# Time mixing with its row statistics on ScalarE, other banks and order, and channel mixing with earlier casts

## What was changed

In time mixing:

- The row statistics leave VectorE (`bn_stats`, `bn_aggr`) for two passes of ScalarE with a running sum (`means`, `deviations`); the inner rows `hn` leave VectorE for ScalarE (`inner_rows`). VectorE keeps small products (`scales`).
- Transposes use banks 6 and 7 in turn instead of 6 alone; the gates `r` use 6 and 7, and from the fifth on 4 to 7, instead of 4 and 5; the router's logits and ranks move to banks 4 and 5.
- The order of the engines' programs is changed: ranks a chunk's step later, the shifted rows of k and v on ScalarE ahead of the last four gates, the columns ahead of the step's exponential.
- The store of `x` and the load after it go by tiles of 128 rows instead of whole chunks.

In channel mixing, each weight cast is issued when the chunk's first bank is full, ahead of the eight scatters instead of behind them.

```diff
     def transposes(c):
         for tt in range(4):
-            out.append((("tr", c, tt), 6))
+            out.append((("tr", c, tt), 6 + tt % 2))
-    def gates(c, pair):
-        for j in range(2):
-            out.append((("r", c, 2 * pair + j), 4 + j))
+    def gate(c, i):
+        out.append((("r", c, i), 4 + (i + 2) % 4 if i >= 4 else 6 + i % 2))
...
             for q2 in range(8):
+                bk, nth = fill["cwk", q2, 0]
+                e.wait_ge(full[bk], nth + 1)
+                if q2 > 0 and n_moe < len(moe):
+                    ...  # the cast, e.dma_start(bw[...], w[...])
                 for j in range(8):
                     ...  # one scatter after bank 2 * j
-                if q2 > 0 and n_moe < len(moe):
-                    ...  # the cast
...
+            def means(c):
+                for tt in range(4):
+                    ...  # waits for the tile's load and for the last reader of hn
+                    e.activation(hn[tt][:], xc[c % 3][:, tt, :], AF.Identity,
+                                 accum_out=xsum[:, tt:tt + 1]).then_inc(a_seq, n.up())
+                ...
+                e.activation(nmean[:], xsum[:], AF.Copy, scale=-1.0 / E).then_inc(a_seq, n.up())
+            def deviations(c):
+                e.wait_ge(a_seq, n.n)
+                for tt in range(4):
+                    e.activation(hn[tt][:], xc[c % 3][:, tt, :], AF.Square, bias=nmean[:, tt:tt + 1],
+                                 accum_out=xvar[:, tt:tt + 1]).then_inc(a_seq, n.up())
+            def inner_rows(c):
+                e.wait_ge(nmh_ok, c + 1)
+                for tt in range(4):
+                    e.activation(hn[tt][:], xc[c % 3][:, tt, :], AF.Identity,
+                                 bias=nmh[:, tt:tt + 1], scale=hs[:, tt:tt + 1]).then_inc(hn_ok, 1)
...
             for c in range(N1):        # ScalarE
                 for i in range(8):
                     ...
+                    if more and i == 2:
+                        rstd(c + 1)
+                    if more and i == 3:
+                        columns(c + 1)
                     ...                # exponential, inverse
-                        if i == 1:
-                            rstd(c + 1)
-                        if i == 3:
-                            columns(c + 1)
-                            shifted(c + 1, "r")
+                    if more and i == 0:
+                        means(c + 1)
+                    if more and i == 1:
+                        deviations(c + 1)
+                    if more and i == 2:
+                        inner_rows(c + 1)
+                    if more and i == 3:
+                        shifted(c + 1, "r")
                     ...                # rows, gates 0 to 3 at i == 4 to 6, as before
-                        if i == 7:
-                            gates(c + 1, 2)
-                            gates(c + 1, 3)
-                            shifted(c + 1, "k")
-                            shifted(c + 1, "v")
+                    if more and i == 7:
+                        shifted(c + 1, "k")
+                        shifted(c + 1, "v")
+                        gate(c + 1, 4)
+                        gate(c + 1, 5)
+                        gate(c + 1, 6)
+                        gate(c + 1, 7)
...
-            def stats(c):              # VectorE
-                ...  # 8 bn_stats of 512 columns, 4 bn_aggr
-            def rows(c):
-                ...  # nmr, rat
-                for tt in range(4):
-                    e.tensor_scalar(hn[tt][:], xc[c % 3][:, tt, :], mv[:, tt, 0:1], hs[:, tt:tt + 1],
-                                    ALU.subtract, ALU.mult).then_inc(hn_ok, 1)
+            def scales(c):
+                e.wait_ge(rstd_ok, c + 1)
+                ...
+                e.tensor_tensor(nmh[:], nmean[:], hs[:], ALU.mult).then_inc(v_seq, n.up())
+                e.tensor_tensor(nmr[:], nmean[:], rs[:], ALU.mult).then_inc(v_seq, n.up())
+                e.wait_ge(v_seq, n.n)
+                e.tensor_tensor(rat[:, 4 * c:4 * c + 4], rs[:], ihs[:], ALU.mult).then_inc(nmh_ok, 1)
...
                     if c + 1 < N1:
-                        if i == 1:
-                            stats(c + 1)
                         if i == 2:
-                            rows(c + 1)
+                            scales(c + 1)
                         if i == 4:
                             mixed(c + 1, "r")
-                        if i == 5:
+                        if i == 6:
                             routes(c + 1)
                         if i == 7:
-                            ranks(c + 1)
                             mixed(c + 1, "k")
                             mixed(c + 1, "v")
```

More of the change, by code:

```diff
@@ L55, in bank_plan, with project @@
     wo = 0
-    def project(c, i):
-        out.append((("k", c, i), i % 2))
-        out.append((("v", c, i), 2 + i % 2))
+    def project(nm, c, i):
+        out.append(((nm, c, i), (0 if nm == "k" else 2) + i % 2))
     def transposes(c):
         for tt in range(4):
-            out.append((("tr", c, tt), 6))
-    def gates(c, pair):
-        for j in range(2):
-            out.append((("r", c, 2 * pair + j), 4 + j))
+            out.append((("tr", c, tt), 6 + tt % 2))
+    def gate(c, i):
+        out.append((("r", c, i), 4 + (i + 2) % 4 if i >= 4 else 6 + i % 2))
     def outputs(c, pair):
@@ L73, in bank_plan @@
     transposes(0)
-    out.append((("log", 0), 7))
+    out.append((("log", 0), 4))
     for c in range(N1):
+        more, later = c + 1 < N1, c > 0
         for i in range(8):
-            project(c, i)
+            project("k", c, i)
+            project("v", c, i)
             if c == 0 and i < 4:
[L79 to L84, removed]
-                if i == 3:
-                    transposes(c + 1)
-                if i == 4:
-                    out.append((("log", c + 1), 7))
-                if i == 5:
[L90 to L93, removed]
-                if i == 7:
-                    gates(c + 1, 2)
-                    gates(c + 1, 3)
+                gate(0, 2 * i)
+                gate(0, 2 * i + 1)
+            if i == 0 and later or i == 2 and not later:
+                out.append((("rank", c), 5))
+            if later and i == 2:
+                outputs(c - 1, 0)
+            if later and i == 3:
+                outputs(c - 1, 1)
+            if more and i == 3:
+                transposes(c + 1)
+            if later and i == 4:
+                outputs(c - 1, 2)
+            if later and i == 5:
+                outputs(c - 1, 3)
+            if more and i == 5:
+                gate(c + 1, 0)
+                gate(c + 1, 1)
+            if more and i == 6:
+                out.append((("log", c + 1), 4))
+            if more and i == 6:
+                gate(c + 1, 2)
+                gate(c + 1, 3)
+            if more and i == 7:
[3 more added lines that the diff above has]
+                gate(c + 1, 7)
     out.append((("count",), 7))
@@ L210, in build_nc @@
     bnst = small("bnst", [P, 4, 2, 6], F32)
-    mv = small("mv", [P, 4, 2], F32)
     ln1 = small("ln1", [P, 4], F32)
@@ L217, in build_nc @@
     nmr = small("nmr", [P, 4], F32)
+    nmh = small("nmh", [P, 4], F32)
+    nmean = small("nmean", [P, 4], F32)
+    xsum = small("xsum", [P, 4], F32)
+    xvar = small("xvar", [P, 4], F32)
     ng = [small(f"ng{i}", [P, 8], F32) for i in range(2)]
@@ L313, in build_nc @@
         x0_ld = [sem(f"x0_ld{i}") for i in range(4)]
-        x_ld = [sem(f"x_ld{i}") for i in range(3)]
-        x1_st = [sem(f"x1_st{i}") for i in range(3)]
+        x_ld = [[sem(f"x_ld{i}_{t}") for t in range(4)] for i in range(3)]
+        x1_st = [[sem(f"x1_st{i}_{t}") for t in range(4)] for i in range(3)]
         x2_ld = [[sem(f"x2_ld{i}_{t}") for t in range(2)] for i in range(2)]
@@ L321, in build_nc @@
         stats_ok, rstd_ok, hn_ok, xn_ok = (sem(n) for n in ("stats_ok", "rstd_ok", "hn_ok", "xn_ok"))
-        tb_ok, xm_ok = sem("tb_ok"), sem("xm_ok")
+        tb_ok, xm_ok, nmh_ok = sem("tb_ok"), sem("xm_ok"), sem("nmh_ok")
         ng_ok, den_ok, rec_ok, rk_ok = (sem(n) for n in ("ng_ok", "den_ok", "rec_ok", "rk_ok"))
@@ L388, in gpsimd_program @@
             for q2 in range(8):
+                bk, nth = fill["cwk", q2, 0]
+                e.wait_ge(full[bk], nth + 1)
+                if q2 > 0 and n_moe < len(moe):
+                    bw, w, ei = moe[n_moe]
+                    e.dma_start(bw[P * ei:P * (ei + 1), :],
+                                w[P * ei:P * (ei + 1), :]).then_inc(cast_moe, 16)
+                    n_moe += 1
                 for j in range(8):
@@ L458, in sync_program @@
             for c in range(1, 3):
-                e.dma_start(xc[c][:], rows3(x_in, c * C1, C1)).then_inc(x_ld[c], 16)
+                for tt in range(4):
+                    r0 = c * C1 + tt * P
+                    e.dma_start(xc[c][:, tt, :], x_in[r0:r0 + P, :]).then_inc(x_ld[c][tt], 16)
             for c in range(N1):
```

(171 more changed lines are left out.)

22 lines of the change are left out of this document (removed).

## What the kernel has to compute

```python
xn = layernorm(x)
# recurrent block on xn
h = ln(xn); h1 = time_shift(h)
xk, xv, xr = (h * m + h1 * (1 - m) for m in (mix_k, mix_v, mix_r))
k, v, r = xk @ Wk, xv @ Wv, xr @ Wr
s = xn + (sigmoid(r) * wkv(k, v, -exp(decay), first)) @ Wo   # time mixing
h = ln(s); h1 = time_shift(h)
kc = square(relu((h * m + h1 * (1 - m)) @ cWk))
s = s + sigmoid((h * n + h1 * (1 - n)) @ cWr) * (kc @ cWv)   # channel mixing
# experts on xn
logits = xn @ router; top 2 of 8, softmax
g = silu(sum of weight * gelu(xn @ w1[e]) @ w2[e])
return x + s * g
```

## Where the time went without the edit

| what | before |
|---|---|
| time, median of 3 (lowest to highest) | 3468.46 us (3437.75 to 3612.27) |
| time of the profiled execution | 3451.27 us |
| its span (slowest core; all cores) | 3449.7 us (3420.6 to 3449.7) |
| PE busy | 2763.0 us, 80% |
| DVE busy | 1418.0 us, 41% |
| ACT busy | 1071.3 us, 31% |
| POOL busy | 317.3 us, 9% |

### Its profile

The page is one execution under the profiler, slowest core; times in us unless marked ns, Lnnn a source line. Parts: engine busy times, 40 slices in busy tenths (PEclk is TensorE's granted clock), DMA queues, the critical chain, the costliest instruction groups (busy, mean ns, idle before and its releaser), DMA issues.

```text
span 3449.7 us, 47343 instructions; the slowest of 8 cores (3420.6 to 3449.7 us)
## 1 busy us (share of the span) xinstructions
PE 2763.0 (80%) x17507; PEld 1697.8 (49%) x17697; DVE 1418.0 (41%) x2516; ACT 1071.3 (31%) x1725; POOL 317.3 (9%) x335
## 2 busy tenths in 40 slices
PE   4676677777578888889999999999999999999600
PEld 1232222323245555556766766666666666666400
DVE  5778787887633333333443431111111111111277
ACT  4644555454323333333343321111111111111111
POOL 0000000000011111110000001111111111111241
PEclk9777776777889999999999999999999999999855
DMA  9997888786626657651001026336345353361499
GB/s 184 104 141 99 134 135 128 122 110 116 232 59 71 80 74 79 75 68 44 32 26 50 25 86 208 134 128 209 122 166 184 109 210 133 130 226 38 132 321 315
DMA packets 76479, 434.25 MB, mean 126 GB/s; under 512 B 15888, under 2 KB 16016, under 8 KB 67872
## 3 DMA queue, kind: packets, MB, share of 16 engines
q0 software_dynamic: 32672, 274.36, 40.3%
q1 hardware_dynamic: 43584, 156.85, 14.2%
HBM read 639.22 MB, written 165.22 MB: 233 GB/s over the span
## 4 chain that ended last, share of the span: by engine, by line
PE 60%; DMA 16%; DVE 12%; issue 9%; ACT 2%; DVEq 0%; SPq 0%; ACTq 0%; POOL 0%; POOLq 0%
PE ps L700 16%; PE ps L716 15%; PE ps L673 10%; PE ps L659 8%; DMA s_f<-x 8%; PE ps L572 5%; DMA y<-cx 3%; PE ps L539 2%; PE ps L638 2%; DMA x_f<-xc 1%; DMA Wr_s<-Wr 1%; DVE xm_k L986 1%; DVE xm_r L986 1%; DVE bnst L956 1%; DVE ngc L1007 1%
## 5 line engine op out<-in xcount | busy, mean ns | idle before, releaser
L659 PE MATMUL ps<-xk,cwk 128*128 128x256 bf16 x4096 | 466.6, 277 | 112.5 <-ACT rel L901 112.5
L700 PE MATMUL ps<-xT,w1s 128*128 128x256 bf16 x4992 | 554.2, 273 | 1.2 <-DVE xT L1333 1.2
L716 PE MATMUL ps<-w2s,he 128*128 128x512 bf16 x2418 | 534.5, 379 | 12.6 <-issue 10.5
L700 PEld LDWEIGHTS ps<-xT,w1s 128*128 128x128 bf16 x4992 | 489.9, 98 | 67.2 <-issue 1.3
L659 PEld LDWEIGHTS ps<-xk,cwk 128*128 128x128 bf16 x4096 | 405.6, 99 | 170.9 <-issue 115.2
L920 ACT ACTIVATE he<-ps 128x512 bf16<-128x512 f32 x312 | 186.3, 597 | 966.6 <-PE ps L700 966.6
L673 PE MATMUL ps<-cwv,kc 128*128 128x512 bf16 x2000 | 444.4, 379 | 2.5
L716 PEld LDWEIGHTS ps<-w2s,he 128*128 128x128 bf16 x2496 | 241.5, 98 | 293.3 <-issue 7.8
L673 PEld LDWEIGHTS ps<-cwv,kc 128*128 128x128 bf16 x2048 | 199.7, 98 | 237.9
L1344 DVE CAST yo<-ps 128x512 bf16<-128x512 f32 x156 | 96.9, 683 | 508.1 <-PE ps L716 508.1
L1217 DVE TENSOR_TENSOR kc<-rel 128x512 bf16<-128x512 f32 x256 | 173.6, 688 | 280.5 <-ACT rel L901 244.1
(11 more groups left out here) (190 smaller groups left out, 2628.5 us busy)
## 6 DMA issues: line engine op xcount, KB each, us to landing
bw<-w POOLq DMA_DIRECT2D x16, 4096.0 KB
ys<-yo SPq DMA_DIRECT2D x39, 512.0 KB, 3.9
x_f<-xc SPq DMA_DIRECT2D x8, 2048.0 KB, 7.2
x<-x_f SPq DMA_DIRECT2D x32, 512.0 KB, 3.8
s_f<-x SPq DMA_DIRECT2D x32, 512.0 KB, 4.3
cx<-x SPq DMA_DIRECT2D x32, 512.0 KB, 15.9
cs<-s_f SPq DMA_DIRECT2D x32, 512.0 KB, 18.8
y<-cx SPq DMA_DIRECT2D x32, 512.0 KB, 16.7
```

The costliest lines, as they stand in the source:

```text
L659: m = e.matmul(ps[bk][:, C2 * f:C2 * (f + 1)], cwk[j // 4][:, kk, col:col + P], xk2[:, kk, :], start=(kk == 0), stop=(kk == 7))
L700: m = e.matmul(ps[bk][:, 256 * f:256 * (f + 1)], w1s[i][:, j // 2, kk, col:col + P], xT[i][:, kk, :], start=(kk == 0), stop=(kk == 7))
L716: m = e.matmul(ps[4 + 2 * tt + nh][:], he[:, kk, P * tt:P * (tt + 1)], w2s[i][:, kk, 512 * nh:512 * (nh + 1)], start=(kk == 0), stop=(kk = ...
```

## A guess before measuring

In time mixing no single engine was the bound: VectorE was busiest, and TensorE, ScalarE and VectorE waited in turn. 3,468 us less 85 (time mixing) and 30 (channel mixing) gave about 3,353 us, expected 3,270 to 3,450.

## Measured

Run time went down by 3.2%.

The changed kernel takes 3340.10 us (median of 5 runs) beside 3440.78 us for the kernel before; the ratio is 0.968, with a 95% interval of 0.963 to 0.973, so it is faster by 3.2%.

A forecast was written before the change was run, and what follows sets the result against it.

The forecast's parts named there:

- The three waits counted at a third: Time mixing: waits for residual's banks (7.1 us), transpose bank copy (6.9) and shifted rows (6.0) overlap; about a third counted.
- Statistics off VectorE, 7.8 us per chunk, less 2 us on ScalarE: Time mixing: row statistics and inner rows leaving VectorE save 7.8 us per chunk; ScalarE's added passes mostly fit its waits.
- its 85 us for time mixing: Time mixing: 12 us saved in each of seven chunks, from VectorE's work and the waits, less 2 us for ScalarE.
- Casts of channel mixing, 30 us of 96: Channel mixing: chunks of 80 us become 64 without casts, 96 us over six; early casts counted at about a third.
- The fear that the load of the previous chunk's second tile would queue behind the whole cast: Channel mixing: that load queues behind the cast, holding statistics needed 14 us into the chunk; six chunks lose about 15 us.
- The prediction's slower side: Six channel-mixing chunks lose about 15 us more, time mixing gives back only 30 us: about 3,530 us; slower at 0.08.

## Afterwards

### Why the prediction came true, and where its terms were off

The time lay inside the range and 13 us from the predicted 3353 us; beside the kernel before, at 3440.78 us, the gain is 101 us, where 115 were predicted from 3468 us. That it came so close is luck: two terms of time mixing were wrong in opposite directions and met, and the term of channel mixing rests on a race that goes one way or the other.

- **Main cause.** TensorE, VectorE and ScalarE waited for each other around the gates of the next chunk, and the new banks and order took these waits away: gates that need not wait for the residual's banks, two banks for the transposes, and shifted rows of k and v ahead of the last gates. With the old banks and the old place of these gates put back alone, a chunk that no expert cast disturbs took 102 us instead of 82 to 84, time mixing 51 us more of the 88 us that it had gained, and the kernel 3372 to 3397 us.
- **The three waits counted at a third.** The prediction took some 6 of about 20 us per chunk, on the ground that the waits overlap each other. This is the step that failed: with the old banks and the old place of the last gates put back together, they cost 19 us. In the trace of the kernel before (core 4) they stand apart, in a chunk of 108 us: TensorE waits for the transposes' copies at 301 to 310 us and for the residual at 328 to 336 us, VectorE for the shifted rows at 359 to 364 us. What each is worth alone was not tested.
- **Statistics off VectorE, 7.8 us per chunk, less 2 us on ScalarE.** Right in size: with the statistics back on VectorE an undisturbed chunk took 89 us, 6 us more. ScalarE's three passes cost it 13.3 us per chunk (14.7 were counted as the most). Over the whole stage only 21.5 us of this arrive.
- **Nothing counted for the input.** Seven chunks of 25 us less would have been 175 us; time mixing gave 88. The faster chunks now wait for the last tile of their input, whose load stands behind a weight cast of 4 MB: the last four distances between chunks are 94 us on average instead of 82 to 84. With the ten casts of expert weights taken out of time mixing, chunks from the fourth on took 82 to 83 us, and the stage 51 us less. The prediction had looked only for the casts of channel mixing. That its 85 us for time mixing came out as 88 is two errors that cancel.
- **Casts of channel mixing, 30 us of 96.** Not shown. With the casts' old place put back alone, channel mixing took 1043.7 us beside 1015.1 us in the changed kernel's profiled execution, 29 us more; but in three other traces, of kernels that have the early casts and differ in time mixing, it took 1041 to 1056 us, no less than with the old place. The fear that the load of the previous chunk's second tile would queue behind the whole cast was right as a mechanism, but it happened in 10 of 40 chunks of the profiled execution, and in 24, 17 and 17 of 40 in the three others, and not in all six of a core: load and cast are often issued within about a microsecond of each other, and the one that comes first decides. A cast issued 7 us later ended it, and the kernel took 3275.5 us. The other 40 of the 69 us that channel mixing took less came with the changed time mixing, with the casts at either place: with the old place kept, the casts' last packets moved 40 us behind the issue instead of 45, and the store behind them held up the next load for 27.5 us instead of 35.8. Why the casts were quicker stays open.

The prediction's slower side asked for this stall in every chunk and only 30 us from time mixing; neither came.

### What to carry to other kernels

When several engines wait for each other around a chunk, look at which step each wait stands: here three waits at different steps of a chunk, 20 us by their rows, were worth 19 us together to the bank plan and order that removed them. Before counting such a sum, ask what else the faster chunk must be on time for: here the loads, in time for slower chunks, held up the faster ones. A small load that a short wait hangs on should be issued ahead of a large background transfer, with microseconds to spare, and not beside it. Where two issues race, one trace does not price their order: the same code of channel mixing took from 1015 to 1056 us.

### What the runs showed of the hardware

A 512 KB load of channel mixing lands in 3.7 us (median, core 4 of the changed kernel). Issued 0.3 us or more behind a 4 MB cast it takes 27 to 39 us (eight of eleven such loads of that execution; for the others the trace has no landing), though the two are issued by different engines; issued ahead of the cast or at most 0.2 us behind it, it held up one chunk of 31. The Trainium skill, "DMA: Bandwidth & Descriptors", section "Queues, rings and completion order", says that each DMA engine takes turns between the queues that have work, a packet at a time. The trace agrees. For the load issued 0.8 us behind its cast at 977.30 us, the profile counts from 983 to 999 us (core 4; packets, MB, share of 16 engines; first the queue of the cast, then that of the load):

```profile
q0 software_dynamic: 96, 3.15, 100.2%
q1 hardware_dynamic: 96, 0.39, 7.0%
```

The load moves as many packets as the cast, but of 4 KB where the cast's have 32 KB. Both have 128 packets of data, so a load that takes turns with the cast needs as long as the cast: in all 11 such loads of this execution the last packet moved within 0.4 us of the cast's last one (here 25.0 and 24.8 us behind the cast's issue), and the eight landed 4 to 8 us later. Whether a load in larger packets would land sooner was not tried.
